# A scan fused with a feed-forward layer: the loop over chunks 3 to 7 written out on every engine

## The edit

On all four engines the loop becomes a Python loop, so the program holds each chunk's instructions once, and every semaphore value and slice is a constant. The order of the work on each engine, the tables, the buffers and the banks stay as they are.

```diff
 # gpsimd
-            with pool.Fori(1, NC) as c:
+            for c in range(1, NC):
                 chunk(c)
 # scalar
-            with act.Fori(3, NC) as c:
+            for c in range(3, NC):
                 chunk(c, True, True, NO_PIECES)
 # vector
-            with dve.Fori(3, NC) as c:
+            for c in range(3, NC):
                 chunk(c, True, True, NO_PIECES)
 # tensor
-            with pe.Fori(3, NC) as c:
+            for c in range(3, NC):
                 chunk(c, True, True)
```

## The computation

```python
def _rk4_step(q, p, drive, coupling, bias):
    # derivative: q - q**3/3 - p + drive + tanh(q) @ coupling.T + bias, and EPSILON*(q + ALPHA - BETA*p)
    dq1, dp1 = _derivative(q, p, drive, coupling, bias)
    ...
    q_next = q + DT / 6.0 * (dq1 + 2 * dq2 + 2 * dq3 + dq4)
...
shared = jax.nn.silu(x @ ws_gate) * (x @ ws_up) @ ws_down
probs = jax.nn.softmax((x @ router_w).astype(jnp.float32), axis=-1)
topw, topi = jax.lax.top_k(probs, K)          # K = 4 of E = 32, then normalised into combine
g = jnp.einsum('th,ehi->eti', x, w_gate)
u = jnp.einsum('th,ehi->eti', x, w_up)
routed = jnp.einsum('eti,te,eih->th', jax.nn.silu(g) * u, combine, w_down)
out = x_in + shared + routed                  # x: (32, 32, 256), one output row per token
```

## Baseline

| what | value |
|---|---|
| median of 3 runs | 334.46 us (333.77 to 335.0) |
| profiled execution | 333.99 us, span 332.1 us |
| TensorE (PE) busy | 285.8 us, 86% of the span, 2,711 matmuls |
| VectorE (DVE) busy | 260.4 us, 78%, 1,137 instructions |
| ScalarE (ACT) busy | 227.9 us, 69%, 1,022 |
| GpSimd (POOL) busy | 149.2 us, 45%, 364 |
| chain that ended last | PE 41%, DVE 23%, ACT 13%, issue 13%, POOL 6% |
| DMA queues for instructions | 25 packets, 0.29 MB |
| granted TensorE clock | 1.00 of full speed |

### One profiled run, no edit

One profiled execution on the slowest core, in us unless ns is written; L12 is line 12 of the kernel. 1 busy time (PEld: TensorE's weight loads), 2 busy tenths in 40 slices (PEclk: granted clock), 3 DMA queues, 4 the chain that ended last, 5 costly groups with the idle time before them and its releaser, 6 DMA issues.

```text
span 332.1 us, 9698 instructions
## 1 busy us (share of the span) xinstructions
PE 285.8 (86%) x2711; PEld 159.7 (48%) x2711; DVE 260.4 (78%) x1137; ACT 227.9 (69%) x1022; POOL 149.2 (45%) x364
## 2 busy tenths in 40 slices
PE   2335486779889998999999999999999999999994
PEld 1223243345445554555455545555555555554552
DVE  1677779999889878889788888888888888886461
ACT  5779978787777686777677777776777758653220
POOL 3666536464435454555455445544554445410000
PEclk9999999999999999999999999999999999999999
DMA  5998870411822644133313242323331223272352
GB/s 153 248 241 192 253 234 23 128 32 38 156 39 50 42 82 64 34 68 71 71 32 63 47 80 46 63 47 63 63 63 40 55 50 64 44 101 59 63 103 58
DMA packets 83325, 28.42 MB, mean 86 GB/s; under 512 B 76866, under 2 KB 82788, under 8 KB 83300
## 3 DMA queue, kind: packets, MB, share of 16 engines
q1 hardware_dynamic: 83300, 28.13, 41.8%
HBM read 12.39 MB, written 1.05 MB: 40 GB/s over the span
## 4 chain that ended last, share of the span: by engine, by line
PE 41%; DVE 23%; ACT 13%; issue 13%; POOL 6%; DVEq 1%; SPq 1%; DMA 1%; POOLq 0%; ACTq 0%
PE ps_up L894 11%; PE ps_gate L894 10%; PE ps_out L931 9%; DVE hid L774 6%; PE ps_out L933 4%; DVE hid L784 3%; POOL th_lo L436 3%; DVE y L692 2%; PE ps_scan L886 2%; DVE base L684 2%; ACT th_hi L521 2%; ACT y_by L528 2%; ACT th L522 2%; DVE ps_cube L664 1%; ACT wd L572 1%
## 5 line engine op out<-in xcount | busy, mean ns | idle before, releaser
L436 POOL TENSOR_TENSOR th_lo<-th,th_hi 128x64 f16<-128x64 f32 x128 | 46.8, 366 | 92.4 <-ACT th L522 92.4
L774 DVE SCALAR_TENSOR_TENSOR hid<-ps_up,comb,silu 128x96 f32<-128x96 f32 (+2 forms) x288 | 71.1, 297 | 8.0 <-issue 3.3
L931 PE MATMUL ps_out<-wd,hidT 128*128 128x512 f16 x224 | 76.9, 378 | 0.0
L886 PE MATMUL ps_scan<-th_lo,coup_hi 128*128 128x32 f16 x256 | 43.4, 182 | 21.3 <-POOL th_lo L436 20.4
L933 PE MATMUL ps_out<-wd,hidT 128*128 128x256 f16 x224 | 60.9, 272 | 0.0
L881 PE MATMUL ps_scan<-th_hi,coup_hi 128*128 128x32 f16 x256 | 45.3, 182 | 13.9 <-ACT th_hi L521 13.4
L784 DVE TENSOR_TENSOR hid<-hid 128x256 f16<-128x256 f32 x112 | 53.1, 485 | 3.5 <-ACT hid L588 2.2
L521 ACT ACTIVATE th_hi<-y 128x64 f16<-128x64 f32 x96 | 24.2, 252 | 46.1 <-DVE y L692 45.2
L882 PE MATMUL ps_scan<-th_hi,coup_hi 128*128 128x32 f16 x256 | 44.3, 178 | 0.0
L884 PE MATMUL ps_scan<-th_hi,coup_lo 128*128 128x32 f16 x256 | 44.3, 178 | 0.0
L883 PE MATMUL ps_scan<-th_hi,coup_lo 128*128 128x32 f16 x256 | 44.3, 178 | 0.0
(11 more groups left out here) (106 smaller groups left out, 712.8 us busy)
## 6 DMA issues: line engine op xcount, KB each, us to landing
stage_g<-in_L_ffn_w_gate_dram SPq DMA_DIRECT2D x8, 384.0 KB, 5.8
stage_u<-in_L_ffn_w_up_dram SPq DMA_DIRECT2D x8, 384.0 KB, 6.5
stage_d<-in_L_ffn_w_down_dram SPq DMA_DIRECT2D x4, 768.0 KB, 6.8
out_dram<-x_tok SPq DMA_DIRECT2D x32, 32.0 KB, 1.6
x_tok<-in_x_dram SPq DMA_DIRECT2D x4, 224.0 KB, 6.3
hidT<-hid SPq DMA_TRANSPOSE x56, 3.1
stage_g<-in_L_ffn_ws_gate_dram SPq DMA_DIRECT2D x2, 256.0 KB, 3.4
stage_u<-in_L_ffn_ws_up_dram SPq DMA_DIRECT2D x2, 256.0 KB, 3.0
```

Of the source, the lines that this page charges most:

```text
L436: tt(th_lo[:, :, :], th[:, :, :], th_hi[:, :, :], sub).then_inc(th_lo_ok, 1)
L774: last = stt(out=hid[:, g % HS, a:b], in0=up_bank(g)[:, a:b], scalar=CSCALE if e is None else comb[:, e:e + 1], in1=silu_slot(g)[:, a:b], ...
L886: mm(acc, coup_hi[:, 0, to], th_lo[:, 0, :], start=False, stop=False)
L931: mm(ps_out[:, :], hidT[:, g, i, :], wd[:, tile, :, :].rearrange("p a h -> p (a h)"), start=(g == 0 and i == 0), stop=False, skip_group_ch ...
```

## Forecast, written ahead of the run

It took about half of a chunk as bound by TensorE's queue, half by the scan's round trip; branches 0.4 us and register work 0.7 us, together about 1.1, gave 334.46 - 1.1 = 333.4 us, range 331.8 to 335.2.

## On the chip

New time over old: 0.9925, so faster.

The changed kernel takes 332.25 us in the median of 4 runs (331.32 to 332.41), against 334.73 us of the kernel before in the same comparison. The ratio is 0.9925, with a 95% interval of 0.9897 to 0.9953: it is faster by 2.5 us, a little over twice what was forecast, and the time lies inside the range.

What follows compares the result with a forecast made beforehand.

Steps and rivals of the forecast that it cites:

- a shorter issue helps only in the half of a chunk that the scan bounds: About half of each looped chunk, including its start, is the scan's round trip; only there can shorter issue help; no size.
- TensorE's idle time, 1.0 us a chunk, is a cap: In each of five chunks at most TensorE's 1.0 us of idle time can go, which would give 329.5 us.
- The four backward branches: At the loop's backward branches: 0.0 to 0.29 us saved for each of four, likely 0.1, so 0.4 us.
- The register work: Wait-value work on the chain, such as 0.14 us between two products at a chunk's end; over five chunks 0.7 us.
- The way to the other side: Fetching written-out instructions stalls each of five chunks by 0.5 us, giving 336.9 us; held unlikely, slower had chance 0.10.

## Looking back

### Why the prediction was right about the direction, and wrong about the size

The main cause of the measured gain is the register arithmetic that VectorE's own loop puts ahead of its semaphore waits, at the few places of a chunk where VectorE bounds the scan. In the loop the value of each wait is worked out from the loop's counter right ahead of the waiting instruction. (A chunk, one pass of the loop, has four steps, 0 to 3, of four stages each.) With all four loops and their branches kept, and only the wait values of VectorE's product groups made ready in an idle stretch earlier in the pass, the kernel took 331.99 us against 334.30 us of the kernel before; with the whole change it was 332.25 against 334.73 us. A chunk took 34.17 us, against 34.62 us before and 34.08 us with the whole change.

The forecast was a gain of 1.1 us, with a time within 0.5% as the likeliest outcome; the gain was 2.5 us, or 0.75%, inside the stated range.

- **That a shorter issue helps only in the half of a chunk that the scan bounds.** Right as far as the engines go. Written out on VectorE alone the kernel took 331.96 us, and its chunks were within 0.01 us of those of the whole change. Written out on the other three engines alone, a chunk stayed at 34.61 us. These three executed most of the control instructions that the change removes (585 of 821, counting executed instructions), and they cost nothing in the chunks.
- **That TensorE's idle time, 1.0 us a chunk, is a cap.** This was not a sound bound. TensorE's busy time in a chunk itself fell, from 33.63 to 33.25 us with the same matmuls, since a busy TensorE in these rows isn't one at its peak: records of 0.38 us stand 0.22 us apart (186.91 and 187.12, before). The saving did stay under the supposed cap, with 0.54 us.
- **The four backward branches at 0.1 us each, 0.4 us in all.** The mechanism was right: VectorE's idle 0.29 us at a chunk's edge vanished, and the first result of the chunk (y) came 0.83 us sooner after the chunk's start (q_new). In the next stage 0.66 us of that was given back, because ScalarE takes up that y only behind the copy of the chunk's tokens, and this came only 0.17 us sooner. All of step 0 was shortened by 0.08 us, branch and register operations together. With a compare-and-branch that does not jump, and two register operations around it, put back at each chunk of the written-out kernel, chunks 4 to 6 took 34.21 to 34.30 us, 0.13 to 0.22 us over the 34.08 us of a chunk without. So 0.1 us was of the right order; the jump back itself was not put back alone.
- **The register work, 0.14 us once a chunk, 0.7 us in all.** This is the step that failed: the term was sized from one piece of the chain, 0.14 us between two products in the last stage of step 3, taken for register work. VectorE is not idle there: the three products run for 0.70 us without a pause in both kernels. The register work stands ahead of the first of them (0.27 us after the instruction in front, then 0.12), and at several more places in each chunk. That this stage fell by 0.15 us, about the size of the piece, is luck. The first stage of step 1 fell by 0.27 us, that of step 2 by 0.24 us, the last stage of step 2 by 0.08 us and the last of step 3 by those 0.15 us. They sum to 0.74 us; with the 0.08 us of step 0, and what other stages gave back, 0.54 us remain. Times five that is 2.7 us, less 0.37 us of new gaps (next point) and with 0.07 us by which the first pass before was longer than the others; the five chunks of the profiled executions differ by 2.42 us. The gap of 0.17 us ahead of the products of step 1, larger than the piece that was taken, stood in the list of waits of the kernel before, and it was not counted.
- **The way to the other side, stalls from fetching written-out instructions.** The forecast held a stall of 0.5 us in every chunk possible (its sum comes to 337.0 us, not 336.9) but unlikely. The instruction queues did move more, 0.55 instead of 0.29 MB. The price is small: two of the five chunks are longer than the others, by 0.12 and 0.25 us. On VectorE's timeline of the kernel after, the longer one has this line:

```profile
225.38 0.23 DVE L669 SCALAR_TENSOR_TENSOR x_third<-mixed,y_lag 128x64 f32<-128x64 f32 x1 [0.20 <-issue]
```

With VectorE alone written out, the same two chunks were longer by the same amounts; with VectorE in its loop neither was. So the gaps belong to VectorE's written-out program. They are regular: counting every VectorE record of the trace, register operations and waits too, extra intervals of about 0.25 us stand at records 574, 702, 958, 1086 and 1214 of the kernel after, all whole multiples of 128 apart; most are hidden in other waits. With each of VectorE's chunks in a loop of one pass, one stage of chunk 7 lasted 2.00 us instead of 1.65, with such an interval at record 1342, on the same grid. With VectorE alone written out, six packets of 8 KB come by the instruction queues between 150 and 290 us (from 155.14 to 271.18), about one for every 128 records, and the gaps that can be seen begin about 1 us ahead of one. This points to the fetch of VectorE's instructions; no run changed the fetch alone. The forecast's reason for holding it unlikely, that the written-out chunk 2 shows no such gaps, was a misreading: the chain of the kernel before has pieces without a visible wait there of 0.29 us (at 82.17) and 0.15 us (at 108.28), 128 records apart.

Left open are 0.56 us by which the kernel with only the other three engines written out was faster than the kernel before (333.66 against 334.22 us), with chunks of the same length.

### What to carry to other kernels

Before you unroll a loop to save control instructions, find the engine and the places where an instruction that ends a wait of the others stands right behind register work; only there did the loop cost time here, and it sufficed to unroll that engine, or nearly so to make its wait values ready in an idle stretch. Count such gaps through a whole pass and not only those that the chain of waits happens to name, and look at what the engine runs in a piece of the chain before you take it for a gap. A gap removed at the edge of a pass is worth only what the next meeting of the engines doesn't take back.

### What the runs showed of the hardware

- **Register operations ahead of a wait on VectorE cost 0.08 to 0.09 us each where nothing covers them.** One ahead of base: 0.35 us from the cubic term to base instead of 0.26. Two ahead of the last products of step 3: 0.28 us from p_now to the product (220.59 to 220.87) instead of 0.12 (220.01 to 220.13). Three ahead of the products of step 1 cost 0.17 us together, and the first of them starts with q_new and runs beside it (197.86 and 197.85). Where two stood around the start of a subtraction of 0.51 us (202.82, with the products at 203.26), no idle time is recorded; the second of them ran while the subtraction did (202.87). The Trainium skill says in "Advanced Engine Details and Errata", section "Sequencer Loop", that a control instruction executes in microcode and that other engine instructions can be read and queued meanwhile; the gaps after short instructions, and their absence beside a long one, agree with it.
- **A compare-and-branch that does not jump, with two register operations around it, cost VectorE about 0.14 us between two chunks.** With the three, the subtraction started 0.25 us after q_new; with none 0.11 us; with a register move alone, at the first chunk, also 0.11 us. Where the loop jumped back it was 0.49 us (187.95 to 188.44). By VectorE's records the next one starts 0.08 to 0.10 us after the compare-and-branch where it does not jump, and 0.27 to 0.33 us after it where it does. The Trainium skill gives about 108 ns for a compare-and-branch in the same page, "Advanced Engine Details and Errata", section "Control Flow Timing". The 0.08 to 0.10 us without a jump are near that figure; for the jump back it is too low.
- **A granted clock of 0.57 of full speed over 4 us of chunk 1** (63 to 67 us) delayed the scan by 0.87 us in the profiled execution after, where only GpSimd's program differs from before. In the microsecond ahead of it TensorE was busy for 0.39 us, and for 0.36 us in the kernel before, where the clock stayed at 1.00. What brought it on was not tried; GpSimd's loop does not decide it, as the clock also fell to 0.57 over 57 to 61 us with VectorE alone written out.
